# A graph layer's opening stage in another order: h split through PSUM, node rows before edge lists, fetching from the fifth group

**Profiler page.** The page is one execution under the profiler, slowest core; times in us unless marked ns, Lnnn a source line. Parts: engine busy times, 40 slices in busy tenths (PEclk is TensorE's granted clock), DMA queues, the critical chain, the costliest instruction groups (busy, mean ns, idle before and its releaser), DMA issues.

```text
span 954.9 us, 20123 instructions
## 1 busy us (share of the span) xinstructions
PE 808.7 (85%) x6623; PEld 646.4 (68%) x6623; DVE 626.5 (66%) x1266; ACT 420.5 (44%) x1108; POOL 712.1 (75%) x744
## 2 busy tenths in 40 slices
PE   0245989999989999899899899999998998988984
PEld 0134778777777777777777777777776776777773
DVE  6867967676666666666766666676666667666751
ACT  3885344444344344434443443344344344434432
POOL 6788777777777777777777777777777777777773
PEclk9965999999999999999999999999999999999996
DMA  8423484434443344344334433443443344344321
GB/s 213 139 68 89 146 242 99 102 90 90 101 101 85 95 102 97 85 100 97 90 94 97 101 85 94 101 101 80 100 101 83 97 101 95 86 100 102 84 70 32
DMA packets 91575, 96.39 MB, mean 101 GB/s; under 512 B 47084, under 2 KB 65902, under 8 KB 90917
## 3 DMA queue, kind: packets, MB, share of 16 engines
q1 hardware_dynamic: 67470, 58.48, 22.2%
q0 software_dynamic: 23488, 36.08, 18.5%
q10 hardware_dynamic: 598, 1.60, 0.6%
HBM read 88.87 MB, written 7.22 MB: 101 GB/s over the span
## 4 chain that ended last, share of the span: by engine, by line
POOL 69%; issue 25%; DVE 2%; DMA 1%; ACT 1%; POOLq 1%; PE 1%; ACTq 0%; DVEq 0%
POOL hsrc L435 69%; DVE stats L691 1%; DMA dst_row<-dst 1%; DMA h_rows<-hk 0%; ACT hk L522 0%; ACT hk L518 0%; POOLq L463 0%; DMA hsrc<-h_rows,idx 0%; PE tr_ps L1063 0%; DVE hk L673 0%; DVE hk L675 0%; POOLq L102 0%; DVE base L681 0%; POOLq L466 0%; DVE top L682 0%
## 5 line engine op out<-in xcount | busy, mean ns | idle before, releaser
L435 POOL DMA_INDIRECT hsrc<-h_rows,idx x709 | 686.5, 968 | 218.0 <-issue 215.9
L1044 PE MATMUL row_ps<-table,choose 128*128 128x288 bf16 x4753 | 607.0, 288 | 23.3 <-DVE choose L763 23.3
L1044 PEld LDWEIGHTS row_ps<-table,choose 128*128 128x128 bf16 x4753 | 461.5, 99 | 149.4 <-DVE choose L763 21.3
L763 DVE TENSOR_TENSOR choose<-col_ids,const_ps 128x3200 bf16<-128x3200 bf16 x194 | 338.8, 1784 | 8.1 <-PE row_ps L1044 2.4
L538 ACT ACTIVATE msg<-msg 128x768 f32<-128x768 f32 x103 | 86.8, 843 | 498.9 <-DVE msg L802 496.7
L802 DVE TENSOR_TENSOR msg<-msg,hsrc 128x192 f32<-128x192 f32 x400 | 117.8, 355 | 266.0 <-DMA hsrc<-h_rows,idx 265.6
L1016 PE MATMUL win_ps<-pick,msg 128*96 128x80 f32 x1660 | 167.8, 256 | 68.6 <-ACT msg L538 65.0
L1016 PEld LDWEIGHTS win_ps<-pick,msg 128*96 128x96 f32 x1660 | 155.9, 170 | 93.1 <-issue 90.1
L529 ACT ACTIVATE pick<-node_id,less_rel 128x80 f32<-128x80 f32 x830 | 218.9, 346 | 0.0
L533 ACT ACTIVATE pick<-pick 128x640 f32<-128x640 f32 x104 | 76.5, 736 | 3.3
L774 DVE TENSOR_REDUCE hsrc<-row_ps 128x96 f32<-128x288 f32 x97 | 43.7, 451 | 0.0
(11 more groups left out here) (105 smaller groups left out, 148.5 us busy)
## 6 DMA issues: line engine op xcount, KB each, us to landing
msg<-edge_attr SPq DMA_DIRECT2D x103, 336.0 KB
hsrc<-h_rows,idx POOLq DMA_INDIRECT x709, 2.5
src_all<-src SPq DMA_DIRECT2D x97, 64.0 KB, 3.0
msg<-edge_attr SPq DMA_DIRECT2D x103, 48.0 KB
xh_rows<-xk SPq DMA_DIRECT2D x1, 2352.0 KB, 10.1
xk<-xh_rows SPq DMA_DIRECT2D x1, 2304.0 KB
out<-hk SPq DMA_DIRECT2D x24, 96.0 KB
idx<-src SPq DMA_DIRECT2D x103, 3.5 KB
```

The source lines that it names most:

```text
L435: nc.gpsimd.indirect_dma_start(out=hsrc_s[:, j * D:(j + 1) * D], out_offset=None, in_=h_rows, in_offset=bass.IndirectOffsetOnAxis(ap=idx_s ...
L763: nc.vector.tensor_tensor(choose[:, k0:k1, :], col_ids[:, k0:k1, :], src_ps.unsqueeze(1).broadcast_to([P, k1 - k0, P]), ALU.is_equal).then ...
L1044: last = nc.tensor.matmul(row_ps[s % 2][:, 0:PARTS * D], choose[:, k, :], table[:, k, :, :].rearrange("p c d -> p (c d)"), start=(k == 0), ...
```

**Timings so far.**

| what | before |
|---|---|
| time, median of 3 runs | 959.53 us (959.0 to 963.02) |
| time of the profiled execution | 956.88 us |
| its span | 954.9 us |
| GpSimd (POOL) busy, with its issue gaps part of the chain that ended last | 712.1 us, line 435 has 69% of the chain, "issue" 25% |
| TensorE (PE) busy | 808.7 us (85%) |
| VectorE (DVE) / ScalarE (ACT) busy | 626.5 / 420.5 us |
| gathers from h_rows, line 435 | 709, mean 968 ns |
| last gather from x ends, first gather from h_rows starts | 36.94 us, 39.08 us |
| VectorE waits for the edge lists, then works on them | until 9.79 us, then to 13.64 us |
| gathers well over 0.94 us between 55 and 115 us | 3.13, 3.22, 1.30, 3.12, 2.91, 3.27 and 3.01 us |
| VectorE ends the sum of group 0, 1, 2, 3, 4 | 43.0, 55.9, 68.3, 75.3, 83.5 us |
| group 7, group 8: first gather starts | 84.06 us, 97.12 us |
| granted TensorE clock, 48 to 72 and 72 to 96 us | 0.66, 0.56 |

**Computes.**

```python
h = jnp.maximum(_layernorm(x, axis=-1), 0.0)
msg = jax.nn.relu(h[src] + edge_attr)
aggr = jax.ops.segment_sum(msg, dst, num_segments=x.shape[0])
t = h + aggr
t = jax.nn.relu(t @ W1 + b1) @ W2 + b2
out = x + h + jax.nn.relu(t)
```

**Change tried.** Three things change. h is split with TensorE and PSUM: two matmuls form h minus its high part in a PSUM bank (ten chunks of five columns), ScalarE rounds the middle part out of PSUM, and VectorE subtracts it from the same bank into the low part. The load and the normalisation of x come ahead of the edge lists (`dst_row`), and in the opening all four engines take their steps in another order. FG goes from 6 to 4, so TensorE fetches the eighth tile of groups 4 and 5 too. The addition `xk = xk + hk`, which was 49 instructions on one column each behind three groups, is seven instructions on seven columns each behind seven groups; four of the 13 copies of transposed h go from ScalarE to VectorE.

```diff
-    FG = 6
+    FG = 4
...
-        h_rest = choose[:, :, :].rearrange("p k e -> p (k e)")[:, 0:TA * D * 2].bitcast(F32)
+        split_ps = [row_ps[0], row_ps[1], win_ps[1]]
...
 sync:
-            for g in range(NS, (FR + 1) * NS):
+            for s in range(NS):
+                load_idx(NS + s, s, 1)
+                load_src_all(NS + s, s)
+            for s in range(NS):
+                load_attr(NS + s, s, 1)
+            for g in range(FR * NS, LAG * NS + NS - 1):
                 load_group(g, g % NS, g // NS)
...
 scalar: the three loads of xk's second half now stand ahead of the five of dst_row
...
+            def middle_part(c):
+                k0, k1 = chunks[c]
+                act.wait_ge(rest_ready, c + 1)
+                nc.scalar.copy(table[:, k0:k1, 1, :],
+                               split_ps[c % 3][:, 0:(k1 - k0) * D].rearrange("p (k d) -> p k d", d=D)
+                               ).then_inc(mid_done, 1)
...
 vector: the work on dst_row (rows_ready) now stands behind the two halves of x
+            row_moments(0)
...
+            sum_rows(0)
...
+            def low_part(c):
+                k0, k1 = chunks[c]
+                dve.wait_ge(mid_done, c + 1)
+                nc.vector.tensor_tensor(table[:, k0:k1, 2, :],
+                                        split_ps[c % 3][:, 0:(k1 - k0) * D].rearrange("p (k d) -> p k d", d=D),
+                                        table[:, k0:k1, 1, :], ALU.subtract).then_inc(lo_done, 1)
...
-            def rest_of_h(b):
...
-                    last = nc.vector.tensor_tensor(
-                        h_rest[:, (k - k0) * D:(e - k0) * D].rearrange("p (k d) -> p k d", d=D),
-                        hk[:, k * D:e * D].rearrange("p (k d) -> p k d", d=D), table[:, k:e, 0, :], ALU.subtract)
...
+            dve.wait_ge(lo_done, NCH)
+            for g in range(NX, FG):
+                group(g, g, FIRST)
+            for j in range(HA, NH):
+                copy_h(j)
+            for g in range(NS - 1):
+                add_window(g, g, FIRST)
...
-            for g in range(NS + 1, FR * NS):
+            for g in range(NS + 1, LAG * NS):
                 group(g, g % NS, g // NS)
                 n = g - (NS + 1)
-                for k in range(n, TK, NS - 1):
-                    part = slice(k * D, (k + 1) * D)
-                    last = nc.vector.tensor_tensor(xk[:, part], xk[:, part], hk[:, part], ALU.add)
+                part = slice(n * XB * D, min((n + 1) * XB, TK) * D)
+                last = nc.vector.tensor_tensor(xk[:, part], xk[:, part], hk[:, part], ALU.add)
...
 tensor:
+            def rest_of_h(c):
+                k0, k1 = chunks[c]
+                if c >= 3:
+                    pe.wait_ge(lo_done, c - 2)
+                nc.tensor.matmul(split_ps[c % 3][:, 0:(k1 - k0) * D], ident[:, :], hk[:, k0 * D:k1 * D],
+                                 start=True, stop=False)
+                nc.tensor.matmul(split_ps[c % 3][:, 0:(k1 - k0) * D].rearrange("p (k d) -> p k d", d=D), ident_less[:, :], table[:, k0:k1, 0, :],
+                                 start=False, stop=True).then_inc(rest_ready, 1)
...
+            pe.wait_ge(lo_done, NCH)
+            window(1, FIRST)
+            fetch_rows(NS, 0)
+            window(2, FIRST)
+            window(3, FIRST)
+            tail_window()
```

More of the change, by code:

```diff
@@ L52, in gnn_kernel @@
     FR = 2
-    FG = 6
+    FG = 4
     NX = 3
     late = [-(-(FG - s) // NS) for s in range(NS)]
-    assert NS < FG <= FR * NS
+    assert FG == NS
     BC = 2
@@ L68, in gnn_kernel @@
     ADD = 2
-    PIECES = 5
+    CB = 5
+    XB = 7
     LAG = 3
@@ L72, in gnn_kernel @@
     AJ = 8
+    assert LAG * NS - (NS + 1) == -(-(-(-N // P)) // XB)
     assert NM + P == P * (-(-N // P))
@@ L141, in gnn_kernel @@
         ident = sb("ident", [P, P])
+        ident_less = sb("ident_less", [P, P], BF16)
         dst_row = sb("dst_row", [NG, GE], I32)
@@ L250, in gnn_kernel @@
         added = sems("added")
[L251 to L254, removed]
+        ident_ready = sem("ident_ready")
+        h_copied_late = sem("h_copied_late")
+        hi_done = sem("hi_done")
+        rest_ready = sem("rest_ready")
+        mid_done = sem("mid_done")
+        lo_done = sem("lo_done")
         col_ids_ready = sem("col_ids_ready")
@@ L293, in gnn_kernel @@
         NH = len(hsteps)
+        h_banks = [win_ps[0], y_ps[0], tr_ps[0], tr_ps[1]]
+        h_bank = [h_banks[j % 4] for j in range(NH - 1)] + [y_ps[0]]
+        HA = NH - 3
+        chunks = [(k, min(k + CB, k1)) for k0, k1 in batches for k in range(k0, k1, CB)]
+        NCH = len(chunks)
+        assert NH == 13 and NCH == 10 and len(split_ps) == 3
         def landed(s, rnd):
@@ L372, in _ @@
             sp.dma_start(xt[0:NT, :], xh_rows[NM:N, :]).then_inc(xh_in, 16)
-            with sp.Fori(FR + 1, LAG + 1) as i:
-                for s in range(NS):
-                    load_group(i * NS + s, s, i)
+            load_group(LAG * NS + NS - 1, NS - 1, LAG)
             with sp.Fori(LAG + 1, ROUNDS) as i:
@@ L491, in _ @@
         def _(act):
+            act.wait_ge(x_padded, 1)
+            act.dma_start(xk[0:WHOLE, TA * D:TK * D], x_rows[0:WHOLE, TA * D:TK * D]).then_inc(half_in[1], 16)
+            act.dma_start(xk[WHOLE:P - 1, TA * D:TK * D], x_rows[WHOLE:P - 1, TA * D:TK * D]).then_inc(half_in[1], 16)
+            act.dma_start(xk[P - 1:P, TA * D:KL * D], x_end[:, TA * D:KL * D]).then_inc(half_in[1], 16)
             act.dma_start(dst_row[0:NW, :], dst_main[0:NW, :]).then_inc(edges_in, 16)
@@ L498, in _ @@
             act.dma_start(dst_row[NF:NG, GPE:GE], dst[E1 - P:E1].rearrange("(o e) -> o e", o=1)).then_inc(edges_in, 16)
[L499 to L502, removed]
             act.dma_start(tail_src[:, :], src[E1:E].rearrange("(e o) -> e o", o=1)).then_inc(tail_in, 16)
@@ L534, in pick_nodes, with relu_only, relu @@
                                      ).then_inc(picked[s], 1)
-            def relu(s, rnd):
+            def relu_only(s, rnd):
                 act.wait_ge(summed[s], rnd + 1)
                 nc.scalar.activation(msg[s][:, :], msg[s][:, :], ACT.Relu).then_inc(relu_done[s], 1)
+            def relu(s, rnd):
+                relu_only(s, rnd)
                 last = isinstance(rnd, int) and rnd * NS + s + 1 == NG - 1
@@ L551, in high_part @@
                 nc.scalar.copy(table[:, k0:k1, 0, :], hk[:, k0 * D:k1 * D].rearrange("p (k d) -> p k d", d=D)
[L552 to L558, removed]
+                               ).then_inc(hi_done, 1)
+            def middle_part(c):
[4 more added lines that the diff above has]
+                               ).then_inc(mid_done, 1)
             def copy_h(j):
@@ L564, in copy_h @@
                     sums[:, 0:P * TK].rearrange("f (p k) -> f k p", k=TK)[:, k0:k1, :],
-                    tr_ps[j % 2][0:D, 0:(k1 - k0) * P].rearrange("f (k p) -> f k p", p=P)).then_inc(h_copied, 1)
+                    h_bank[j][0:D, 0:(k1 - k0) * P].rearrange("f (k p) -> f k p", p=P)).then_inc(h_copied, 1)
             high_part(0)
             std_of_rows(0)
+            high_part(1)
+            for c in range(0, 3):
+                middle_part(c)
+            copy_h(0)
+            copy_h(1)
             act.wait_ge(list_copied, LB)
             pick_nodes(0, 0, FIRST)
-            for j in range(NH // 2):
+            for c in range(3, 6):
+                middle_part(c)
+            std_of_rows(1)
+            for j in range(2, 6):
                 copy_h(j)
+            for c in range(6, 9):
+                middle_part(c)
+            std_of_rows(2)
+            for j in range(6, HA - 1):
+                copy_h(j)
+            middle_part(9)
+            copy_h(HA - 1)
             relu(0, FIRST)
-            std_of_rows(1)
-            for j in range(NH // 2, NH):
-                copy_h(j)
             relu(1, FIRST)
-            high_part(1)
-            std_of_rows(2)
-            middle_part(0)
             relu(2, FIRST)
             relu(3, FIRST)
-            middle_part(1)
             act.wait_ge(t_summed, 1)
@@ L651, in _ @@
             nc.vector.memset(sums[:, P * TK:N + WIN], 0.0)
+            dve.wait_ge(consts, 5)
+            nc.vector.tensor_scalar(ident_less[:, :], ident[:, :], -1.0, None, ALU.mult).then_inc(ident_ready, 1)
             def row_variance(stats, mean, dif, var, done):
@@ L676, in scale_rows @@
                                         ALU.add).then_inc(done, 1)
[L679 to L684, removed]
             for b, (k0, k1) in enumerate(batches):
@@ L702, in _, with row_moments, sum_rows @@
                            scaled)
+            def row_moments(s):
+                dve.wait_ge(gathered[s], 16 * EG)
+                for j in range(EG):
+                    last = nc.vector.bn_stats(e_stats[s][:, j, :], hsrc[s][:, j * D:(j + 1) * D])
+                last.then_inc(e_stats_done[s], 1)
+                dve.wait_ge(e_stats_done[s], 1)
```

(137 more changed lines are left out.)

**Predicted.** GpSimd's gathers were taken to bound the kernel while no index list is late. Savings of 1.8 + 2.5 + 7.0 + 4.9 = 16.2 us, less 3.5 us of new waiting, took 959.5 to 947 us, range 941 to 954.

**Outcome.** About level: a run takes 0.27% less time than it did.

The changed kernel takes 956.93 us (median of 20 runs, 954.89 to 959.48), the kernel before 959.77 us (20 runs, 957.79 to 963.02). The ratio is 0.9973, 95% interval 0.9963 to 0.9983, so 2.6 us faster by the ratio (2.8 by the medians). Forecast were 947 us and a range of 941 to 954.

The account below looks back on a forecast made before the run.

Parts of the forecast that it names:

- GpSimd's gathers bound the kernel, as long as no index list is late: From the h_rows gathers on, GpSimd waits only its 0.30 us issue gap, so opening savings come off the end.
- The wait for the stored h shrinks and gives 1.8 us: Opening: edge-list work moves behind x and h, h is ready some 4 us earlier, GpSimd's wait falls from 2.13 to 0.30.
- Two gathers fewer give 2.5 us: Groups 4 and 5: GpSimd drops two gathers at 0.94 + 0.30 us, saving 2.5 us.
- Long gathers give 7.0 + 4.9 = 11.9 us: Gathers beside all-SBUF VectorE work shorten: split saves 7.0 us by PSUM; x + h falls from 6.4 to some 1.5.
- Group 8's list is 3.5 us late: Group 4, now fetched, is summed near 83 us; the list comes near 86, wanted at 83.5: 3.5 us of waiting.
- The way to the other side: Clock stays near 0.56 through new fetches, groups 4 to 7 summed about 5 us late, 20 us of waits: about 963 us.
- Later groups catch up: After group 4's delay: GpSimd needs about 8.8 us for a group, TensorE about 7.9, so later groups catch up.

**Why the prediction was wrong: a round trip moved onto its own deadline.**

The main cause of the outcome is the round trip of x + h through memory. The change spreads the addition x + h over groups 5 to 11, where it had been behind groups 5 to 7, so the result is stored and reloaded just ahead of group 12. That made GpSimd wait 9.27 us for the index list of group 15, 9.0 more than its issue gap of 0.30. With the lists of group 15 issued ahead of the round trip and VectorE's wait for the reload moved behind group 15, and nothing else changed, the kernel went from 0.9973 to 0.9882 of the time before, that is 8.7 us faster by the ratios.

The forecast was that about 12.7 us would be saved (16.2 less 3.5). In the two profiles the opening did save 13.3 us up to group 14. The round trip took 9.0 of them back, and from group 15 to the last gather GpSimd needed 2.3 us more than before (780.74 against 778.42 us). That leaves about the 1.9 us by which the last gather began earlier.

Step by step:

- **GpSimd's gathers bound the kernel, as long as no index list is late.** Right, and it was this condition that broke. After the 9.27 us wait the gathers ran without another wait beyond the issue gap to the last one at 939.80 us, though some took longer than before, which cost 2.3 us.
- **The wait for the stored h shrinks and gives 1.8 us.** The size is near, but by luck: the gathers from h_rows did begin 2.3 us earlier (39.08 to 36.79), but the wait stayed, 2.13 and then 2.36 us. The gathers from x began earlier, because their index list had landed sooner (6.66 to 4.18 us), and h followed by 2.3 us and not 4, because VectorE had to wait for x until 11.78 us, only 1.9 us before it had begun on x in the kernel before (13.64).
- **Two gathers fewer give 2.5 us.** Right: 707 for 709, at 1.25 us each.
- **Long gathers give 7.0 + 4.9 = 11.9 us.** Nearly right. Before, seven gathers were 13.4 us longer than 0.94 us in all. After, beside the split they took 0.94 to 0.98 us, and three beside pieces of x + h took 1.74 to 1.76 us, 2.4 us in excess, where 1.5 had been allowed. That is 11.0 us. With most of the split's subtractions left out of the kernel before, the time fell by 6.4 us (ratio 0.9920, 0.9901 to 0.9939), which agrees with the 7.0 within the interval.
- **Group 8's list is 3.5 us late.** Right in place and near in size: 2.80 us, of which 2.5 is more than the issue gap; group 4 was summed at 83.5 us, where about 83 had been said. The way to the other side, TensorE's clock near 0.56 through the new fetches and 20 us of late lists, didn't come: the granted clock was 0.93 from 60 to 72 us and 0.78 from 72 to 84, where it had been 0.50 before. The wait isn't steady. In three variants that differ from the changed kernel only later, it was 3.52, 4.30 and 6.83 us, and it grew as the granted clock from 60 to 72 us fell: 0.93, 0.89, 0.72 and 0.64 in this order. These are four executions, and no run shows that the clock is the cause.
- **"Later groups catch up."** This step failed: it put the cost of everything behind group 8 at nothing. It compared TensorE's and GpSimd's rates and never asked when the moved addition ends and who waits for it. By these terms group 15 should have begun 2.3 + 2.5 + 11.0 - 2.5 = 13.3 us earlier than before, at 150.0 us. It began at 159.06. The 9.0 us between are the round trip.

Why moving one wait wasn't enough: there were two in parallel, each of about the same length. The index list of group 15 stood behind the store and the reload in SyncE's queue, issued at 152.17 us though group 11 had been summed by 136.6. And VectorE waited for the reload from 137.4 to 158.4 us, which held back the sum of group 12, and with it the list of group 16. With only the list moved ahead, GpSimd waited 7.79 us at group 16 instead, ratio 0.9956. With only VectorE's wait moved, GpSimd waited 9.35 us at group 15, as in the changed kernel, ratio 0.9929. In the kernel before neither cost anything to GpSimd, because the store went out at 114.15 us, behind group 7, and VectorE had four more groups to work on before it needed the reload.

TensorE is in the chain of waits of the changed kernel from 159 to 448 us, and that reads like the cause. It is the backlog of the same 21 us: with both waits moved, TensorE fetched as much, had no share of the chain between 150 and 500 us, and the kernel was fastest.

The backlog has a small cost of its own, and it fits the 2.3 us above. The 350 gathers from group 15 on took 441.01 us in the changed kernel (to 600.07 us), 438.55 in the kernel before and 438.42 with only VectorE's wait moved; the 271 gathers behind them took 339.73, 339.87 and 339.64 us. In the changed kernel the gaps weren't longer there, the gathers were: of the 336 from group 17 on, 21 took over 1.0 us in each of the two kernels in which VectorE stood still (the changed one and the one with only the list moved ahead), and 4 to 11 in the four others, one execution each. What lengthens a single gather there isn't shown.

The Trainium skill, "SBUF — State Buffer", section "Who interferes with whom", says that a VectorE instruction with two inputs in SBUF holds up a GpSimd instruction that reads SBUF, while one with at most one SBUF input doesn't. The traces agree: six gathers of 2.91 to 3.27 us beside stretches with two SBUF inputs, 0.94 us beside 1.85 us of work with one input in PSUM. One gather of the kernel before, shown below, doesn't follow the rule.

What stays open: the variant with only VectorE's wait moved was about 4 us faster than the changed kernel, where none was expected. The backlog may account for about 2.6 us of it (441.01 against 438.42 us); the rest is within the intervals of the two ratios. Nor was it tried why group 8's wait varies between 2.8 and 6.8 us. And the 8.7 us rest on medians: the two profiled executions are 5.1 us apart, with 4.0 us more of waiting at group 8 in the faster one.

**What to carry to other kernels.**

When a change spreads a side computation over more steps, follow its last piece to its consumer: the step that waits for it, and every transfer that stands behind it in the same queue, have deadlines too. Where a wait moves little or nothing after one fix, look for a second of the same length in parallel, and take both away in one kernel before dropping the theory. Where gathers on GpSimd bound a kernel, as here, look for stretches of VectorE work with two operands in SBUF beside the long ones, and try one operand in PSUM.

**What the runs showed of the hardware that was not expected.**

- A GpSimd gather that starts inside a stretch of VectorE instructions with both inputs in SBUF mostly waits for the whole stretch, not for one instruction, though each takes only 0.2 to 0.6 us. With most of the split's subtractions left out of the kernel before, a stretch of 17 additions lasted from 87.55 to 90.49 us and the gather beside it from 87.54 to 91.51. Done in single instructions of 0.85 us, the same additions lengthened three gathers by 0.8 us and the other four by 0.2 us or less.
- One gather of the kernel before got through: it began at 72.45 us inside such a stretch and took 0.95 us, while the one behind it took 1.30. The timelines of GpSimd and VectorE show it; why it wasn't held stays open.

```profile
72.45 0.95 POOL L435 DMA_INDIRECT hsrc<-h_rows,idx  x1 [0.30 <-issue]
73.71 1.30 POOL L435 DMA_INDIRECT hsrc<-h_rows,idx  x1 [0.30 <-issue]
```

```profile
71.36 2.83 DVE L827 TENSOR_TENSOR choose<-hk,table 128x480 f32<-128x480 f32 x5
```

- In the changed kernel an index list of 3.5 KB, issued at 152.17 us behind a reload of 2.3 MB, released the gathers only at 159.06 us, 6.9 us later. The list of group 8, with no such transfer ahead of it, was issued at 83.41 us and released them at 85.79 us, 2.4 us later.
